# First-layer products over all 128 rows, Newton steps on VectorE, and a reordered hand-over to the experts

## What was changed

In the first layer all score products now take rows 0 to 127, in `scores` and in `flipped`; GpSimd clears the rows that were not used before, at the start of the kernel. The Newton step for a unit's layer norm moves from GpSimd (`finish_xm`) to VectorE (`row_scale`, which takes the place of `own_scale`), and ScalarE applies the scale one exponent earlier. Each expert's region in `xd` starts with 128 rows that are cleared once, ahead of everything; a slot's row window is drawn back so that it never passes the region's end, and the eight clearing stores of each layer go. The slot table signals the expert numbers (`soff_ready`) before the row numbers (`srow_ready`), and the weight loads wait only for the first.

```diff
...
                 elif layer == 1:
                     c[i, at:at + 32] = 1.0
     e = np.arange(E)
-    c[:, C_J:C_J + E * NT] = (REGION * e[:, None] + P * np.arange(NT)[None, :]).reshape(1, -1)
+    c[:, C_J:C_J + E * NT] = (REGION * e[:, None] + P + P * np.arange(NT)[None, :]).reshape(1, -1)
     c[:, C_LE:C_LE + E * E] = (e[None, :] <= e[:, None]).reshape(1, -1)
-    c[:, C_SE:C_SE + SLOTS] = P * np.arange(SLOTS)
+    c[:, C_SE:C_SE + SLOTS] = P + P * np.arange(SLOTS)
     return c
...
             def slot_loads(l):
-                sp.wait_ge(sem("ends_ready"), l + 1)
-                for e in range(0, E, 4):
-                    at = nc.values_load_multi_w_load_instructions(
-                        ends[0:1, e:e + 4], engines=[mybir.EngineType.SP], min_val=0, max_val=E * REGION - P)[1]
-                    for i in range(4):
-                        sp.dma_start(xd[bass.ds(at[i], P), :], zeros[:, :]).then_inc(sem(f"pad_in{l}"), 16)
                 sp.wait_ge(sem("soff_ready"), l + 1)
                 held = {}
                 def offset(row, s, top):
-                    if s % 4 == 0:
+                    if s % 4 == 0 and held.get(row, (None,))[0] != s:
                         n = min(4, SLOTS - s)
-                        held[row] = nc.values_load_multi_w_load_instructions(
+                        held[row] = s, nc.values_load_multi_w_load_instructions(
                             soff[0:1, row, s:s + n], engines=[mybir.EngineType.SP], min_val=0, max_val=top)[1]
-                    return held[row][s % 4]
+                    return held[row][1][s % 4]
                 def load_weights(s):
                     e = offset(1, s, (E - 1) * SW)
...
                     sp.dma_start(WS[:, s % WRING, :], w1b[l][:, bass.ds(e, SW)]).then_inc(sem(f"ws_in{s % WRING}"), 16)
                 def load_rows(s):
-                    r = offset(2, s, E * REGION + (E - 1) * P)
+                    r = offset(2, s, E * REGION + PADROWS - P)
                     if s >= RING:
                         sp.wait_ge(sem("xT_ps"), SLOTS * l + s - RING + 1)
                         sp.wait_ge(sem("sid_ready"), SLOTS * l + s - RING + 1)
...
                 for s in range(4):
                     load_weights(s)
-                sp.wait_ge(sem(f"pad_in{l}"), 16 * E)
+                sp.wait_ge(sem("srow_ready"), l + 1)
+                offset(2, 0, E * REGION + PADROWS - P)
                 if l == 0:
-                    sp.wait_ge(sem("xd_clear"), 16)
+                    sp.wait_ge(sem("xd_clear"), 32)
                 sp.wait_ge(sem(f"xd_in{l}"), 16 * PAIRS)
                 for s in range(4):
                     load_rows(s)
...
                 pool.wait_ge(sem(name), count)
-            pool.memset(zeros[:, :], 0.0).then_inc(sem("zero_ready"), 1)
+            pool.memset(zeros[:, 0:D], 0.0).then_inc(sem("zero_ready"), 1)
+            pool.wait_ge(sem("zero_ready"), 1)
+            pool.memset(zeros[:, D:ROW], 2.0 * TOPK * B * Q).then_inc(sem("zero_ready"), 1)
             pool.memset(vbd[:, :, :, :, :], 0.0).then_inc(sem("vbd_zero"), 1)
             pool.memset(onesb[:, :], 1.0).then_inc(sem("ones_ready"), 1)
             pool.memset(one[:, :], 1.0).then_inc(sem("one_ready"), 1)
             pool.memset(kaug[:, :, :, GK:KW].bitcast(F32), 0.0).then_inc(sem("kpad_ready"), 1)
+            pool.wait_ge(sem("kpad_ready"), 1)
+            pool.memset(kaug[96:128, 0, :, 0:GK].bitcast(F32), 0.0).then_inc(sem("rows_zero"), 1)
+            pool.wait_ge(sem("rows_zero"), 1)
+            pool.memset(qaug[96:128, :, :, :].bitcast(F32), 0.0).then_inc(sem("rows_zero"), 1)
+            pool.wait_ge(sem("rows_zero"), 2)
+            pool.memset(NM[0:96, :].bitcast(F32), 0.0).then_inc(sem("rows_zero"), 1)
+            pool.wait_ge(sem("rows_zero"), 3)
             pool.wait_ge(sem("cst_in"), 16)
             pool.tensor_copy(identb[:, :], ident).then_inc(sem("identb_ready"), 1)
             pool.tensor_copy(trib[:, :], cst[:, C_TRI:C_TRI + P]).then_inc(sem("trib_ready"), 1)
...
                 guesses[0] += 1
                 pool.wait_ge(sem("guess_ready"), guesses[0])
                 normalise(pool, link, t0, n, signal)
-
-            def finish_xm(l, u):
-
-                pool.wait_ge(sem("seed_ready"), UNITS * l + u + 1)
-                t0, n = 2 * u, 2
-                newton(pool, link, t0, n, 1)
-                link(pool.tensor_tensor(rstd[:, 2, t0:t0 + n], mv[:, t0:t0 + n, 0], rstd[:, 0, t0:t0 + n], ALU.mult))
-                pool.tensor_scalar(rstd[:, 2, t0:t0 + n], rstd[:, 2, t0:t0 + n], -1.0, None, ALU.mult)\
-                    .then_inc(sem(f"scale_ready{l}"), 1)
-                apart(f"scale_ready{l}", u + 1)
             def scatter_rows(l, u):
...
             def dispatch(l):
                 for u in range(UNITS):
-                    if u < UNITS - 1:
-                        finish_xm(l, u)
                     scatter_rows(l, u)
             pool.wait_ge(sem("norm_own"), 1)
...
             act.wait_ge(sem("gt_in"), 16)
             act.activation(tg[:, :], gt[:, :], ACT.Tanh).then_inc(sem("tg_ready"), 1)
             act.preload_act_table_set("natural_log_exp_and_others")
-            act.wait_ge(sem("zero_ready"), 1)
+            act.wait_ge(sem("zero_ready"), 2)
+            act.dma_start(xd[0:E * REGION, :].rearrange("(e r) d -> r e d", e=E)[0:P, :, :],
+                          zeros[:, :].unsqueeze(1).to_broadcast([P, E, ROW])).then_inc(sem("xd_clear"), 16)
             act.dma_start(xd[E * REGION:E * REGION + PADROWS, :].rearrange("(p r) d -> p r d", r=E),
                           zeros[:, :].unsqueeze(1).to_broadcast([P, E, ROW])).then_inc(sem("xd_clear"), 16)
             act.dma_start(mski, mask.rearrange("(t p) k -> p t k", p=P)).then_inc(sem("mask_in"), 16)
...
             def apply(l, u):
-                if u == UNITS - 1:
-                    act.wait_ge(sem("scale_own"), l + 1)
-                else:
-                    act.wait_ge(sem(f"scale_ready{l}"), u + 1)
+                act.wait_ge(sem("scale_ready"), UNITS * l + u + 1)
                 if u == 0:
                     act.wait_ge(sem("ids_ready"), 1)
                 for t in (2 * u, 2 * u + 1):
...
                     exponent(l, u, 4)
                     if l == 0 and u == 0:
                         router_copies(1)
+                    if u >= 2:
+                        apply(l, u - 2)
                     exponent(l, u, 5)
                     if l == 0 and u < G:
                         if u == 0:
                             act.wait_ge(sem("kl_ready"), 2)
                         k_heads(act, 1, u).then_inc(sem("kaug_ready1"), 1)
                         key_constants(u)
-                    if u >= 2:
-                        apply(l, u - 2)
                     if u + 1 < UNITS:
                         maxima(l, u + 1)
                     if u in (1, 3):
...
                     if l == 0:
                         pe.wait_ge(sem("kaug_ready"), 1)
                         pe.wait_ge(sem("kaug_a"), 2)
+                        pe.wait_ge(sem("rows_zero"), 3)
                     else:
                         pe.wait_ge(sem("kaug_ready1"), JH)
                         pe.wait_ge(sem("kbias_in"), 16 * 2 * H)
...
                         pe.wait_ge(sem(f"qlo_ready{l}"), 1)
                     if l:
                         pe.wait_ge(sem(f"pos_in{b}"), 16)
-                K = P if l else 96
                 t, hf = n // 2, n % 2
                 if n >= 2:
                     pe.wait_ge(sem("max"), 4 * UNITS * l + n - 1)
                 for g in (2 * hf, 2 * hf + 1):
                     at = P * (t % TPB)
-                    last = pe.matmul(bank(g)[:, 0:GK], qaug[0:K, b % 2, g, at:at + P],
-                                     kaug[0:K, l, B * g + b, 0:GK], start=True, stop=(l == 0))
+                    last = pe.matmul(bank(g)[:, 0:GK], qaug[:, b % 2, g, at:at + P],
+                                     kaug[:, l, B * g + b, 0:GK], start=True, stop=(l == 0))
                     if l:
                         last = pe.matmul(bank(g)[:, 0:GK].rearrange("p (j k) -> p j k", j=JH), identb[:, :],
                                          maskb[:, t, :].unsqueeze(1).to_broadcast([P, JH, KV]),
...
                     if u == 0:
                         pe.wait_ge(sem("sel_ready"), 1)
                         pe.wait_ge(sem("kpad_ready"), 1)
-                K, low = (P, 0) if l else (96, 96)
                 at = W2Q * (u % 2)
                 for i in range(2):
                     g = 2 * (k % 2) + i
                     to = bank(4 + f % 2)[0:CH, W2Q * i:W2Q * i + W2Q]
-                    pe.matmul(to, kaug[0:K, l, B * g + b, CH * c:CH * c + CH], qaug[0:K, b % 2, g, at:at + W2Q],
+                    pe.matmul(to, kaug[:, l, B * g + b, CH * c:CH * c + CH], qaug[:, b % 2, g, at:at + W2Q],
                               start=True, stop=False)
```

(56 more changed lines are left out.)

## The computation

```python
x = x + tanh(g_xattn[0]) * L0_xattn(layernorm(x), ctx, ...)      # softmax(q k / sqrt(8)) v, then Wo and bo
x = x + tanh(g_ffn[0])   * L0_ffn(layernorm(x), ...)             # top 2 of 8 experts by softmax probability
x = x + tanh(g_xattn[1]) * L1_xattn(layernorm(x), ctx, ctx, ..., query_pos, key_pos, mask)
x = x + tanh(g_ffn[1])   * L1_ffn(layernorm(x), ...)

# L1_xattn: position bias, mask, and a softmax with 1 added to the denominator
scores = einsum(Q, K) * scale - slopes * (query_pos - key_pos)
scores = where(mask == 0, -inf, scores)
e = exp(scores - max(scores));  attn = e / (1 + sum(e))

# both ffn: logits -> softmax -> top_k(2); h = gelu(x @ w1[e] + b1[e]); y = h @ w2[e] + b2[e]
out = sum(y * topk_probs)
```

## Where the time went without the edit

| | us |
|---|---|
| median of 3 runs | 598.23 (597.93 to 601.44) |
| the profiled execution, its own time | 595.26 |
| its span in the profile | 593.3 |
| TensorE busy | 465.7 (78%) |
| VectorE busy | 305.6 (52%) |
| GpSimd busy | 194.9 (33%) |
| ScalarE busy | 186.9 (31%) |

### One profiled run, no edit

How to read it: one execution, slowest core, us unless ns; L and a number is a source line. 1 busy time by engine, 2 the same in 40 slices (tenths; PEclk the granted TensorE clock), 3 DMA queues, 4 the chain that set the end, 5 groups by cost and what they waited for, 6 DMA issues and landing times.

```text
span 593.3 us, 10549 instructions
## 1 busy us (share of the span) xinstructions
PE 465.7 (78%) x3114; PEld 343.6 (58%) x3114; DVE 305.6 (52%) x1056; ACT 186.9 (31%) x347; POOL 194.9 (33%) x303
## 2 busy tenths in 40 slices
PE   4649999999999993189999717888999409999970
PEld 3325555555555552189898705666666308899870
DVE  4612232433433315256788556656668545666654
ACT  3513232433212132125422232324435312232223
POOL 2370000303303216233555503144334641444450
PEclk9856555557555555598999957989999857999995
DMA  8601102002030001476767381103120155776737
GB/s 196 118 6 30 25 0 55 18 0 73 21 143 19 9 10 45 152 207 201 214 190 230 117 280 39 45 10 90 31 80 23 33 157 144 219 207 213 229 95 213
DMA packets 61352, 62.06 MB, mean 105 GB/s; under 512 B 19740, under 2 KB 45490, under 8 KB 60882
## 3 DMA queue, kind: packets, MB, share of 16 engines
q1 hardware_dynamic: 53136, 51.06, 30.6%
q0 software_dynamic: 4544, 8.44, 4.2%
q10 hardware_dynamic: 3618, 1.91, 1.6%
HBM read 44.97 MB, written 12.23 MB: 96 GB/s over the span
## 4 chain that ended last, share of the span: by engine, by line
PE 56%; SPq 16%; DMA 8%; issue 8%; DVE 7%; ACT 2%; POOL 1%; POOLq 0%; DVEq 0%; ACTq 0%
PE PS L940 11%; PE PS L923 9%; PE PS L921 8%; SPq L409 6%; PE PS L1102 6%; PE PS L882 5%; PE PS L1112 4%; PE PS L1007 3%; DMA arenaA<-in_w1b 3%; SPq L417 3%; SPq L424 3%; DMA X<-in_x 3%; PE PS L1009 2%; PE PS L900 2%; PE PS L969 2%
## 5 line engine op out<-in xcount | busy, mean ns | idle before, releaser
L581 POOL DMA_INDIRECT yd<-arenaB,sidx x78 | 80.0, 1025 | 113.7 <-DVE arenaB L1469 101.2
L544 POOL DMA_INDIRECT xd<-XR,dest x64 | 63.1, 986 | 142.0 <-ACT XR L683 126.8
L1216 DVE TENSOR_REDUCE mx<-PS 128x8 f32<-128x616 f32 x64 | 50.6, 798 | 111.5 <-PE PS L882 83.3
L1102 PE MATMUL PS<-arenaB,arenaA 128*128 128x128 f32 x624 | 88.4, 287 | 10.5 <-DMA arenaA<-in_w1b 7.7
L777 ACT ACTIVATE arenaB<-arenaB 128x512 f32<-128x512 f32 x78 | 49.0, 630 | 130.7 <-DVE arenaB L1454 130.0
L1102 PEld LDWEIGHTS PS<-arenaB,arenaA 128*128 128x128 f32 x624 | 80.0, 201 | 14.8 <-DVE arenaB L1447 8.5
L1112 PE MATMUL PS<-W,arenaB 128*128 x624 | 84.7, 280 | 0.5 <-issue 0.4
L921 PE MATMUL PS<-qaug,kaug 96*103 96x256 f32 (+1 forms) x192 | 76.5, 410 | 8.7 <-issue 6.9
L1454 DVE TENSOR_TENSOR arenaB<-PS,arenaA 128x512 f32<-128x512 f32 x78 | 53.9, 691 | 47.5 <-PE PS L1102 47.1
L1112 PEld LDWEIGHTS PS<-W,arenaB 128*128 128x128 f32 x624 | 76.5, 193 | 1.5 <-issue 1.2
L923 PE MATMUL PS<-NM,sel 32*103 32x256 f32 (+1 forms) x192 | 74.4, 399 | 0.0
(11 more groups left out here) (165 smaller groups left out, 627.3 us busy)
## 6 DMA issues: line engine op xcount, KB each, us to landing
arenaA<-in_w1b SPq DMA_DIRECT2D x78, 322.0 KB, 3.5
arenaA<-xd SPq DMA_DIRECT2D x78, 64.5 KB, 3.3
qaug<-arenaA SPq DMA_DIRECT2D x72, 64.0 KB, 2.0
W<-in_w SPq DMA_DIRECT2D x2, 2048.0 KB, 9.0
arenaA<-yd SPq DMA_DIRECT2D x16, 256.0 KB, 4.8
yd<-arenaB,sidx POOLq DMA_INDIRECT x78
xd<-zeros SPq DMA_DIRECT2D x16, 64.5 KB, 2.3
X<-in_x SPq DMA_DIRECT2D x4, 256.0 KB, 9.4
```

What stands on the lines that cost most here:

```text
L544: pool.indirect_dma_start(xd, bass.IndirectOffsetOnAxis(ap=dest[:, t, k:k + 1], axis=0), XR[:, t, k, :], None).then_inc(sem(f"xd_in{l}"), 16)
L581: pool.indirect_dma_start(yd[l], bass.IndirectOffsetOnAxis(ap=sidx[:, s:s + 1], axis=0), Yb[:, s % 4, :], None, bounds_check=TOPK * B * Q - 1,
L1102: last = pe.matmul(bank(2 + s % 2)[:, P * n:P * n + P], WS[:, s % WRING, P * n:P * n + P], XT[:, s % 2, :], start=True, stop=True)
L1216: dve.tensor_reduce(m, s, AX.X, ALU.max).then_inc(sem("max"), 1)
```

## Forecast, written ahead of the run

The prediction took TensorE as the limit in the first layer's attention, busy throughout but at a granted clock of 0.50. Its terms, 598 - 77 - 6 - 10 + 4, gave about 509 us; it stated 507, range 490 to 535.

## On the chip

The edit saved 13.8% of the run time.

The changed kernel takes 515.15 us (median of 4 runs, 514.04 to 517.0), against 598.08 us for the kernel before in its 4 runs. The ratio is 0.8615, with a 95% interval from 0.8563 to 0.8667: 14% faster.

The account below looks back on a forecast made before the run.

Parts of the forecast that it names:

- the large term: First layer's attention: seven units from about 24 to about 13 us, some 77 us, and 6 us more from the first unit.
- The height is what holds the clock down: First layer's attention: product heights of 96 and 32 rows keep TensorE's clock at 0.50; 128 rows bring it near 1.00.
- a taller product streams no more columns: First layer's score products: making them 128 high with zero rows adds no columns to stream.
- Seven units at 13 us and 6 us from the first: 83 us: First layer's attention: seven units take about 13 us instead of about 24, some 77 us; the first unit gives 6 more.
- 5 us per layer at the hand-over, 10 in all: Between attention and experts: clearing stores go and expert numbers come earlier, saving 5 us per layer, 10 in all.
- Some tenths a unit from VectorE's steps and the earlier apply, 3 us back: Attention units: VectorE's added steps and ScalarE's earlier apply may delay each by some tenths, 3 us over both layers.
- The row memsets fit in GpSimd's idle time at the start: Kernel start: GpSimd clears the added rows in time it would otherwise spend idle.
- 1 us for the large clear: Kernel start: the larger clear of the expert regions costs 1 us.
- 507, because position loads stall less: Second layer's units: fewer stalls waiting for position loads, so 507 us was stated where the sum gave about 509.

## Looking back

### Why the prediction was right, and where its steps missed

The prediction named 507 us with a range from 490 to 535, and its terms summed to 509; 515.15 us was measured. The direction and the size of the large term held. The mechanism named for that term was half of the real one, and smaller terms were off: the hand-overs by 2 us, the start by about 4, and the second half of the program had no term.

**The cause of the outcome.** The whole change took 515.15 us and the kernel before 598.08. The full heights of the first layer's products are the cause: put alone into the kernel before, they gave 516.26 us; taken alone out of the changed kernel, they gave 596.15. They act in two ways on the first attention, which takes 195.4 us with the heights of before and all else changed, and 109.6 with 128 rows. First, in the flipped part, a score product (query times key) of 96 rows and a maxima product (the one that subtracts the row maxima) of 32 rows came in turn, and each change of height left the next weight load exposed, so that neighbours started 0.47 us apart instead of 0.21 at the same low clock. With all flipped products at 32 rows the changes between them were gone, and the stage took 160.4 us at an unchanged clock of 0.53: 35 us for the exposed loads. Second, the clock: from there to 128 rows the stage went to 109.6 us and the clock to 0.91. These 51 us are the clock's for the most part; the rest belongs to changes of height that had remained beside other products. There were 102 of them in that stage against 28 with 128 rows; at 0.26 us each the difference of 74 comes to 19 us, which is an estimate and an upper one. Grouping the products by height without changing any height gave 561.04 us where the alternating order gave 596.15, so the order alone is worth 35 us, a slightly higher clock (0.58 for 0.53) included.

**"The height is what holds the clock down."** Half right. With all flipped products at 32 rows, and each as close to the next as with 128, the clock stayed at 0.53. It didn't follow the number of changes either: 0.58 with 124 of them in the grouped order, 0.53 with 102 of them here. That low height holds the clock down without any change of height is not shown, as no run was free of changes, and half of the flipped products of this one multiplied only zeros. But the prediction counted the clock as the only effect, and the timeline of the kernel before shows the other one, at either clock. In a stretch at 1.00 of its first attention neighbours still start 0.29 us apart, where the changed kernel has 0.12:

```profile
206.96 0.36 PE L923 MATMUL PS<-NM,sel 32*103 32x256 f32 x1
207.25 0.37 PE L921 MATMUL PS<-qaug,kaug 96*103 96x256 f32 x1
```

The step that a taller product streams no more columns was borne out (0.21 us from start to start at 32 rows and at 128) and misled: the row means of 503 and 295 ns for the maxima product were set beside the heights as if one cause were behind them, while the spacing of 0.47 us has a weight load of 0.25 us in it. The size came out right because it was taken unit for unit from the second layer, whose score and maxima products are all of 128 rows and so have both effects in them. For the half of the mechanism that the prediction didn't name, that is luck.

**Which height matters** was left open. With the maxima product at 128 rows and the score products at 96, 517.68 us and a clock of 0.86. With the maxima product at 32 and the scores at 128, 592.28 us and 0.55. With it at 64 and the scores at 96, 597.06 us and 0.54. So 96 rows did as 128 do, in the spacing wholly and in the clock nearly, and 64 as 32.

**Where the 0.26 us of a change come from.** The Trainium skill, page "TensorEngine Tiling (Array Packing)", section "Key Properties", says that a change of the tiling mode, and not just of the tile, drains TensorE; the 0.47 us between neighbours of 96 and 32 rows, against 0.21 between neighbours alike, agree. The same page of the Trainium skill counts modes of 128, 64 and 32 rows (section "Available Configurations"); that 96 beside 128 rows costs nothing (0.21 us) and that 96 beside 64 costs as much as beside 32 (0.47 us) fit it. The Trainium skill, page "TensorE: Matmul & The Clock Gate", section "Why this matters for your kernels", says that a single product of 32 rows takes the time of one of 128; the kernel with all flipped products at 32 rows agrees (0.21 us from start to start at the low clock, as with 128 rows).

**"Seven units at 13 us and 6 us from the first: 83 us."** Measured 84.1 between the first turn of the maxima and the last product for the values, and 82.5 from the first flipped product on. The units read from the changed kernel are 13.5 us in the early part, where ScalarE makes the key constants ahead of the next maxima, and 11.5, 12.0 and 11.0 us later.

**"5 us per layer at the hand-over, 10 in all."** Measured 4.6 and 3.5, 8.1 together. The eight clearing stores are gone from the chain, but behind them stand the scatters: in the second layer the chain runs through GpSimd's last scatters from 392 us on and waits 5.08 us, from 401.55, for the last one to land, before any row can be loaded. The term is of the right kind and 2 us too large.

**"Some tenths a unit from VectorE's steps and the earlier apply, 3 us back."** The size fits the second attention, 101.3 us against 98.6, and the kernel with the heights alone kept 98.7. But it isn't firmly measured: in the eight profiled kernels that have these steps, this stage took from 98.2 us (with the score products of the first layer at 96 rows) to 103.1. The rows name the earlier apply as one possible source: two ScalarE operations that scale the rows of x now stand between the last two exponents, and TensorE waits for the exponent behind them. In the chain of waits of the changed kernel, second attention:

```profile
325.36 1.08 ACT XR L673 x2
326.45 0.49 ACT arenaA L655
326.98 1.07 PE PS L929 x16
```

VectorE's part in it wasn't separated from this. So the gain at the hand-overs (8.1 us) and what the rest of the change costs elsewhere, the large clear with it, nearly cancel: the kernel with the heights alone took 516.26 us, that with everything 515.15.

**"The row memsets fit in GpSimd's idle time at the start", and 1 us for the large clear.** This step failed. The first turn of the maxima came 6.5 us later, and the first flipped product, which is what the rest waits for, 4.8 us later (43.85 us instead of 39.02). The mis-sized term is the large clear: it was put at 1 us and took 4. These 516 KB went out beside the loads of x, whose median landing went from 9.4 to 13.4 us. With that clear issued later, by SyncE, the first flipped product started at 39.79 us, and the whole took 510.27 us instead of 515.15. The clears on GpSimd do fit in its idle time and cost the other 0.8 us at most. They aren't free for VectorE: a four-column operation took 3.06 us instead of 0.17 and ended with the memset beside it, the next one took 1.83 us. The Trainium skill, page "SBUF — State Buffer", section "Who interferes with whom", tells of an exclusive lock on a port pair that GpSimd and VectorE share, which a `tensor_scalar` in a two-port mode can meet; the ends that coincide within 0.03 us agree with it. The chain of waits doesn't run through these operations, though. It runs through the load of the second layer's projections, whose products started at 18.47 us (13.47 before), and through the query products behind them, at a mean clock of 0.61 instead of 1.00 (5.94 us instead of 3.65). Why this load lands later even without the large clear (products from 15.87 us on) stays open.

**"507, because position loads stall less."** The 2 us that were taken off the sum had no row to stand on. The second half of the program had no term at all: experts and end took 3.4 us more than in the one profiled execution of before. The kernel with the heights alone shows the long last stage too (105.9 us, against 104.9 with everything and 102.5 before), and so do all other kernels run, at 104.3 to 107.0 us; why it is longer stays open.

### What to carry to other kernels

Look at the starts of successive products, not only at their durations and at how busy TensorE is: here it was busy for all of 24.6 us in a unit, and 0.26 of each 0.47 us between two products was an exposed weight load. Avoid alternating products of 96 or 128 rows with products of 32 or 64: padding with zero rows cost no time per product and took 14% off, and grouping by height took 6%, in a kernel that left part of the scores out. Price the preparation as well: a clear ahead of everything shared the DMA engines with the first loads and took 4 us. And follow the chain of waits before blaming a stretched operation: the VectorE operations beside the memsets took 4.5 us longer, and the chain didn't run through them.

### What was unexpected

- A change of height between neighbours of 256 columns costs 0.26 us at the low clock and 0.17 at the full one (0.47 against 0.21, 0.29 against 0.12), and 96 beside 128 counts as no change.
- The clock stays down with low products even where these stand as close as tall ones: 0.53 with all flipped products at 32 rows, 0.91 with 128. 64 rows in the place of 32 changed nothing; between 64 and 96 nothing was run.
- Rows that hold only zeros count: with nothing but cleared rows added, the first attention's clock went from 0.54 to 0.91.
- Beside GpSimd memsets of 3.5 and 1.8 us, two VectorE operations of 0.17 us took 3.06 and 1.83 us.
